# A transformer layer on eight cores: softmax division moved from ScalarE to VectorE, barriers between stages removed

## The edit

The three inner `flush()` calls of a sequence go; one stays at its end. Where a barrier gave the order, waits on semaphores stand now: on the Q and K columns of the head pair, on the V tile of each value matmul, and at the loads of `wob` and `crow4`, whose space was in use before. To fit all stages in PSUM, the transposes and V in p1 have one buffer each instead of two, and the two Q/K buffers are allocated for p1 and p2a together. In the tail of a block the logarithm and the exponential of its negative on ScalarE give way to a reciprocal on VectorE, and the spread row sums are put in partitions 64 to 127 of the same PSUM bank as the block's result.

```diff
--- before.py
+++ after.py
@@ -227,25 +227,27 @@
     def seq(self, s):
         S, NT = self.S, self.NT
         scA = ExitStack()
+        scQ = ExitStack()
         try:
+            self.psq = [self.ps(scQ, f"psq{s}_{i}", [128, 512], F32)
+                        for i in range(2)]
             with ExitStack() as sc1:
                 qkT = self.sb(sc1, f"qkT{s}", [128, NH * S], BF16)
                 vsb = self.sb(sc1, f"v{s}", [128, NT * NH * 66], BF16)
                 self.p1(s, sc1, qkT, vsb)
-                self.flush()
                 attnT = self.sb(scA, f"attnT{s}", [128, DC * S], BF16,
                                 side="right")
                 self.p2a(s, sc1, qkT, vsb, attnT)
-                self.flush()
+            scQ.close()
             with ExitStack() as sc2:
                 x1 = self.sb(sc2, f"x1_{s}", [128, NT * D], F32)
                 self.p2b(s, sc2, attnT, x1)
-                self.flush()
                 scA.close()
                 self.p3(s, sc2, x1)
-                self.flush()
+            self.flush()
         finally:
             scA.close()
+            scQ.close()
 
     def p1(self, s, sc1, qkT, vsb):
         S, NT, NQB = self.S, self.NT, self.NQB
@@ -269,10 +271,8 @@
                 stat6 = self.sb(sca, f"st6_{s}", [128, 12], F32)
                 mv = self.sb(sca, f"mv_{s}", [128, 2], F32)
                 rstd = self.sb(sca, f"rs_{s}", [128, 1], F32)
-                ptr = [self.ps(sca, f"ptr{s}_{i}", [128, 1024], BF16)
-                       for i in range(2)]
-                psv = [self.ps(sca, f"psv{s}_{i}", [128, 1024], F32)
-                       for i in range(2)]
+                ptr = [self.ps(sca, f"ptr{s}_0", [128, 1024], BF16)] * 2
+                psv = [self.ps(sca, f"psv{s}_0", [128, 1024], F32)] * 2
                 b_u1 = self.s_u1.n
                 b_tr = self.s_tr.n
                 b_ev = self.s_u1T.n
@@ -281,7 +281,7 @@
 
                 def plan_v(t):
                     sl = t % 2
-                    w_ev2 = b_vev + t - 1 if t >= 2 else 0
+                    w_ev2 = b_vev + t if t >= 1 else 0
                     w_u1T = b_ev + t + 1
 
                     def _vmm(e, t=t, sl=sl, w=v_wv, w2=w_ev2, wu=w_u1T,
@@ -358,7 +358,7 @@
                                         mv[:, 0:1], rstd[:, 0:1],
                                         ALU.subtract, ALU.mult)
                          .then_inc(self.s_u1.h, 1)))
-                    w_ev = b_ev + t - 1 if t >= 2 else 0
+                    w_ev = b_ev + t if t >= 1 else 0
                     v_tr = self.s_tr.inc()
 
                     def _tr(e, sl=sl, w=v_u1, w2=w_ev):
@@ -391,8 +391,9 @@
                 t1b = [self.sb(scb, f"t1b{s}_{i}", [128, 512], F32)
                        for i in range(2)]
                 t2b = self.sb(scb, f"t2b{s}", [128, 512], F32)
-                psq = [self.ps(scb, f"psq{s}_{i}", [128, 512], F32)
-                       for i in range(2)]
+                psq = self.psq
+                self.qkT_base = self.s_qkT.n
+                self.vev_base = b_vev
                 b_qk = self.s_qk.n
                 b_rope = self.s_rope.n
                 b_qkT = self.s_qkT.n
@@ -462,18 +463,13 @@
 
     def p2a(self, s, sc1, qkT, vsb, attnT):
         S, NQB = self.S, self.NQB
-        qkT_done = self.s_qkT.n
-        v_done = self.s_vev.n
         with ExitStack() as sc:
             PT = self.sb(sc, f"PT{s}", [128, 4 * 512], BF16)
             lrow = [self.sb(sc, f"lr{s}_{i}", [1, 512], F32) for i in range(2)]
             rb = [self.sb(sc, f"rb{s}_{i}", [64, 512], F32) for i in range(2)]
             pss = [self.ps(sc, f"pss{s}_{i}", [128, 1024], F32) for i in range(2)]
-            pso = [self.ps(sc, f"pso{s}_{i}", [65, 512], F32) for i in range(2)]
-            psb = [self.ps(sc, f"psb{s}_{i}", [64, 512], F32) for i in range(2)]
-
-            self.add("tensor", lambda e, w=qkT_done, w2=v_done: (
-                e.wait_ge(self.s_qkT.h, w), e.wait_ge(self.s_vev.h, w2)))
+            posb = [self.ps(sc, f"po{s}_{i}", [128, 512], F32) for i in range(2)]
+            pso = posb
 
             pending = None
 
@@ -484,8 +480,11 @@
                     wmask = msk_done.get(j, 0)
                     w_exp = exp_done[j // 2]
 
+                    wv = self.vev_base + j + 1
+
                     def _pv(e, h=h, qb=qb, j=j, K=K, sl4=sl4, sigma=sigma,
-                            we=w_exp, wm=wmask, i_hqb=i_hqb):
+                            we=w_exp, wm=wmask, i_hqb=i_hqb, wv=wv):
+                        e.wait_ge(self.s_vev.h, wv)
                         e.wait_ge(self.s_exp.h, we)
                         if wm:
                             e.wait_ge(self.s_msk.h, wm)
@@ -504,32 +503,28 @@
 
             def plan_tail(h, qb, i_hqb):
                 w_pv = self.s_pvmm.n
-                c1 = self.s_ch.inc()
-                self.add("scalar", lambda e, sl=i_hqb % 2, w=w_pv, c1=c1: (
+                self.add("scalar", lambda e, sl=i_hqb % 2, w=w_pv: (
                     e.wait_ge(self.s_pvmm.h, w),
                     e.copy(lrow[sl][:, :], pso[sl][64:65, :])
-                     .then_inc(self.s_ch.h, 1),
-                    e.wait_ge(self.s_ch.h, c1),
-                    e.activation(lrow[sl][:, :], lrow[sl][:, :], AF.Ln)
                      .then_inc(self.s_lrow.h, 1)))
                 v_l = self.s_lrow.inc()
                 w_rec = self.s_norm.n - 1 if i_hqb >= 2 else 0
                 self.add("tensor", lambda e, sl=i_hqb % 2, w=v_l, w2=w_rec: (
                     e.wait_ge(self.s_lrow.h, w),
                     e.wait_ge(self.s_norm.h, w2) if w2 else None,
-                    e.matmul(psb[sl][0:64, :], self.ones[0:1, 0:64],
-                             lrow[sl][:, :], start=True, stop=True)
+                    e.matmul(posb[sl][64:128, :], self.ones[0:1, 0:64],
+                             lrow[sl][:, :], start=True, stop=True,
+                             skip_group_check=True)
                      .then_inc(self.s_bc.h, 1)))
                 v_bc = self.s_bc.inc()
-                self.add("scalar", lambda e, sl=i_hqb % 2, w=v_bc: (
-                    e.wait_ge(self.s_bc.h, w),
-                    e.activation(rb[sl][:, :], psb[sl][0:64, :], AF.Exp,
-                                 scale=-1.0).then_inc(self.s_rstd.h, 1)))
-                v_e = self.s_rstd.inc()
                 dst = attnT[(h % 2) * 64:(h % 2) * 64 + 64,
                             (h // 2) * S + qb * 512:(h // 2) * S + qb * 512 + 512]
-                self.add("vector", lambda e, sl=i_hqb % 2, d=dst, w=v_e: (
-                    e.wait_ge(self.s_rstd.h, w),
+                c1 = self.s_ch.inc()
+                self.add("vector", lambda e, sl=i_hqb % 2, d=dst, w=v_bc, c1=c1: (
+                    e.wait_ge(self.s_bc.h, w),
+                    e.reciprocal(rb[sl][:, :], posb[sl][64:128, :])
+                     .then_inc(self.s_ch.h, 1),
+                    e.wait_ge(self.s_ch.h, c1),
                     e.tensor_mul(d, pso[sl][0:64, :], rb[sl][:, :])
                      .then_inc(self.s_norm.h, 1)))
                 self.s_norm.inc()
@@ -552,8 +547,13 @@
                         kcol = (2 * (h // 2) + 1) * S
                         hb = 64 * (h % 2)
 
+                        w_head = (self.qkT_base + (2 * (h // 2) + 2) * NQB
+                                  if (qb == 0 and pl == 0) else 0)
+
                         def _smm(e, qb=qb, j0=j0, sl2=sl2, wf=w_free,
-                                 qcol=qcol, kcol=kcol, hb=hb):
+                                 qcol=qcol, kcol=kcol, hb=hb, wh=w_head):
+                            if wh:
+                                e.wait_ge(self.s_qkT.h, wh)
                             if wf:
                                 e.wait_ge(self.s_exp.h, wf)
                             for jj in (j0, j0 + 1):
@@ -617,10 +617,12 @@
             wob = self.sb(sc, f"wob{s}", [128, DC * D], BF16)
             xr = [self.sb(sc, f"xr{s}_{i}", [128, D], F32) for i in range(2)]
             psw = [self.ps(sc, f"psw{s}_{i}", [128, 1024], F32) for i in range(2)]
+            pv_all = self.s_pvmm.n
             for c in range(DC):
-                self.add("sync", lambda e, c=c: e.dma_start(
-                    out=wob[:, c * D:(c + 1) * D], in_=self.wo_b[c])
-                    .then_inc(self.s_ldw2.h, 16))
+                self.add("sync", lambda e, c=c, wp=pv_all if c == 0 else 0: (
+                    e.wait_ge(self.s_pvmm.h, wp) if wp else None,
+                    e.dma_start(out=wob[:, c * D:(c + 1) * D], in_=self.wo_b[c])
+                    .then_inc(self.s_ldw2.h, 16)))
                 self.s_ldw2.inc(16)
             v_wo = self.s_ldw2.n
             b_x1 = self.s_x1.n
@@ -689,9 +691,11 @@
             rsB = [self.sb(sc, f"rsB{s}_{i}", [128, 1], F32) for i in range(2)]
             rows = self.sb(sc, f"rows{s}", [1, 2 * D + 64], F32)
             crow4 = self.sb(sc, f"crow4_{s}", [1, 4 * D], F32)
```

(8 more changed lines are left out.)

## The program it belongs to

```python
# x: (32, 2048, 1024) f32; 16 heads of 64; 8 experts of width 64
h = layernorm(x)
q, k, v = split(h @ W_qkv.T)                  # per head
q, k = rope(q), rope(k)
scores = where(causal, q @ k.T / 8, -inf)
x = x + (softmax(scores) @ v) @ W_o.T
u = layernorm(x)
z = layernorm(u) * ln_g + ln_b
probs = softmax(batchnorm(mean_over_sequence(z)) @ Wr + br)
idx = argmax(probs); gate = probs[idx]        # one expert per sequence
x = x + gate * (relu(z @ W_down[idx] + b_down[idx]) @ W_up[idx] + b_up[idx])
```

## Baseline

| what | before |
|---|---|
| median of 3 runs | 6710.8 us |
| profiled execution | 6739.28 us, span 6737.8 us (cores 6691.8 to 6737.8) |
| busy: TensorE, ScalarE, GpSimd, VectorE | 65%, 30%, 21%, 21% of the span |
| stretch 1000 to 1200 us (attention, sequence 1) | TensorE 165.53 us, ScalarE 110.42, GpSimd 16.09, VectorE 9.57 |
| granted TensorE clock in that stretch | 0.50 |
| granted clock at 500 to 620 us (Q, K and rope) | 0.92 |
| in that stretch | TensorE 74.17 us, GpSimd 96.77, VectorE 48.91 |
| exponential of a pair, 128x1024 | 1113 ns, x1280 |
| VectorE multiply at the end of a block, 64x512 | 683 ns, x256 |

### Its profile

The page is one execution under the profiler, slowest core; times in us unless marked ns, Lnnn a source line. Parts: engine busy times, 40 slices in busy tenths (PEclk is TensorE's granted clock), DMA queues, the critical chain, the costliest instruction groups (busy, mean ns, idle before and its releaser), DMA issues. The chain is left out here.

```text
span 6737.8 us, 45330 instructions; the slowest of 8 cores (6691.8 to 6737.8 us)
## 1 busy us (share of the span) xinstructions
PE 4380.5 (65%) x11412; PEld 1079.3 (16%) x11412; DVE 1397.0 (21%) x2305; ACT 2021.1 (30%) x2503; POOL 1428.8 (21%) x1736
## 2 busy tenths in 40 slices
PE   0266888884346788887335688888534678888833
PEld 0121111111122111112012211111201211111210
DVE  1242000013434100002334300000343420000134
ACT  0002555530000455551000055555000025555300
POOL 0045000002317200000332700000123540000033
PEclk9997555555579555556558855555656975555555
DMA  5310000010121000001021000000102100000101
GB/s 144 106 33 11 0 0 0 1 44 22 50 72 24 2 0 0 0 0 66 0 91 41 16 0 0 0 0 5 61 9 101 30 8 0 0 0 0 53 13 59
DMA packets 151770, 180.38 MB, mean 27 GB/s; under 512 B 89951, under 2 KB 110559, under 8 KB 151015
## 3 DMA queue, kind: packets, MB, share of 16 engines
q1 hardware_dynamic: 151532, 177.48, 8.2%
HBM read 133.41 MB, written 44.04 MB: 26 GB/s over the span
## 5 line engine op out<-in xcount | busy, mean ns | idle before, releaser
L578 ACT ACTIVATE PT<-pss,ecol_s 128x1024 bf16<-128x1024 f32 x1280 | 1424.2, 1113 | 946.6 <-PE pss L560 942.2
L560 PE MATMUL pss<-qkT 64*128 64x512 bf16 x2560 | 1318.9, 618 | 34.2 <-PEq L68 34.2
L494 PE MATMUL pso<-PT,v 128*65 128x512 bf16 (+3 forms) x2560 | 1200.5, 565 | 15.8 <-POOL PT L593 15.8
L593 POOL TENSOR_SCALAR_AFFINE_SELECT PT<-PT 128x128 bf16<-128x128 bf16 x1024 | 274.9, 292 | 3168.5 <-ACT PT L578 3167.7
L520 PE MATMUL psb<-lr,ones_s 1*64 1x512 f32 x512 | 494.9, 1068 | 588.6 <-ACT lr L513 588.6
L533 DVE TENSOR_TENSOR attnT<-pso,rb 64x512 bf16<-64x512 f32 x256 | 174.9, 683 | 3307.1 <-ACT rb L526 3307.1
L426 PE MATMUL psq<-u1T,wqk 128*128 128x512 bf16 x2048 | 481.2, 378 | 223.9 <-DVE t1b L439 223.9
L783 PE MATMUL psz<-t,ones_s 128*1 128x512 f32 x256 | 228.6, 1047 | 488.9 <-DVE t L775 488.9
L452 POOL TENSOR_TENSOR t2b<-qks,ropeB_s 128x512 f32<-128x512 f32 x256 | 324.7, 1269 | 697.1 <-DVE t1b L439 660.6
L369 PE MATMUL ptr<-ident_s,u1b 128*128 128x128 bf16 x512 | 63.8, 304 | 620.7 <-DVE u1b L357 620.7
L494 PEld LDWEIGHTS pso<-PT,v 128*65 128x65 bf16 x2560 | 273.8, 140 | 1131.0 <-issue 1097.6
(11 more groups left out here) (97 smaller groups left out, 2555.1 us busy)
## 6 DMA issues: line engine op xcount, KB each, us to landing
xb<-x SPq DMA_DIRECT2D x64, 512.0 KB, 3.5
xr<-x SPq DMA_DIRECT2D x64, 512.0 KB, 3.5
out<-x2o SPq DMA_DIRECT2D x64, 512.0 KB, 2.6
wqk<-wqk_b SPq DMA_DIRECT2D x64, 256.0 KB, 2.9
cbuf_f<-wqk SPq DMA_DIRECT2D x16, 512.0 KB, 4.4
wvb<-wv_b SPq DMA_DIRECT2D x32, 256.0 KB
wob<-wo_b SPq DMA_DIRECT2D x32, 256.0 KB
wqk_b<-cbuf_b SPq DMA_DIRECT2D x16, 256.0 KB, 2.8
```

What stands on the lines that cost most here:

```text
L494: e.matmul(pso[i_hqb % 2][0:65, sigma:512], vsb[:, j * NH * 66 + h * 66: j * NH * 66 + h * 66 + 65], PT[:, sl4 * 512 + sigma: sl4 * 512 + ...
L560: e.matmul(pss[sl2][:, (jj % 2) * 512: (jj % 2) * 512 + 512], qkT[hb:hb + 64, kcol + jj * 128: kcol + (jj + 1) * 128], qkT[hb:hb + 64, qco ...
L578: e.activation(PT[:, slot0 * 512: slot0 * 512 + 1024], pss[sl2][:, :], AF.Exp, bias=self.ecol[:, 1:2], scale=0.125) \
L593: e.affine_select(PT[:, col:col + 128], PT[:, col:col + 128], pattern=[[1, 128]], compare_op=ALU.is_ge, fill=0.0, base=0, channel_multipli ...
```

## On the chip

New time over old: 0.970, so faster.

The kernel takes 6506.78 us (median of 10 runs) against 6711.86 us before (10 runs). The ratio is 0.970, 95% interval 0.9679 to 0.9721: 205 us, or 3.0%, less. All runs compared here are of the faster of the chip's two states. The profiled executions show the same: spans of 6486.0 to 6515.1 us by core, against 6691.8 to 6737.8 us.

The account below looks back on a forecast made before the run. TensorE was taken to bound the attention stage, at granted clock 0.50. From 6711 us, 184 us for the logarithm and 36 us for barriers left 6491 us, put at 6500 us for small losses, range 6450 to 6565.

Parts of the forecast that it names:

- Logarithm off the path: End of each of 256 attention blocks: removing the 0.63 us logarithm and 0.09 us hand-over from TensorE's wait saves 184 us.
- The second exponential gives nothing: Block tail: ScalarE's second exponential runs beside the next score matmuls, so removing it gives nothing.
- The reciprocal on VectorE is hidden: Block tail: even at six times the 0.68 us multiply, VectorE needs under 5 us; its buffer is wanted after about 8.
- Barriers, 36 us: Gaps before first scores and first output projection: about 4 and 5 us saved, together 4 x 9 = 36 us.
- The single buffers cost nothing: First stage: single buffers cost nothing, since VectorE's own order already frees them in time.
- The added waits on V: 2560 value matmuls: 0.1 us per added wait would cost 256 us, giving about 6750 us; 0.43 us matmuls should cover it.
- The clock stays at 0.50: Attention: TensorE's granted clock stays 0.50, since 15 us stretches without a gap did not raise it.

## Review

### Why the prediction was right

The forecast was 6500 us (6450 to 6565); measured were 6507 us. The main cause of the 205 us is the one it named, and it gives 184 us of them: in attention TensorE works in program order at 1.2 GHz, and at the end of each of the 256 blocks it waits for ScalarE. The logarithm stood in that wait, between the copy of the row sums and the one-row matmul that spreads them. Taking it out shortened every block by 0.72 us. That the total came within 7 us is partly luck: the forecast left out the third barrier (6.4 us gained) and a wait that the single buffers bring (5.9 us lost), and these cancel.

- **Logarithm off the path, 184 us.** Right in mechanism and size. With the tail changed alone the kernel took 6535.5 us against 6719.6 us beside it, ratio 0.9723. The block periods fell from 7.59, 11.50, 15.42 and 19.30 us to 6.87, 10.78, 14.69 and 18.57 us, and 256 x 0.72 is 184 us. The page seemed to say 208 us (the wait fell from 588.6 to 380.1 us), but 24 us of that only moved into the busy time of the value matmuls.
- **The second exponential gives nothing.** Right. A kernel in which ScalarE does the logarithm and the exponential, both behind the one-row matmul, took 6501 us, the same as with the reciprocal within the noise. What counts is the order, not which engine divides. The Trainium skill ("ScalarE: Activation LUTs", "What it computes") advises VectorE's reciprocal over ScalarE's for accuracy; no run here tried ScalarE's. Between VectorE's reciprocal and ScalarE's logarithm and exponential behind the one-row matmul, the runs show no difference in time.
- **The reciprocal on VectorE is hidden.** Right, though it was put at up to six times the multiply without a row. It takes 3359 ns on 64x512, 4.9 times the multiply's 683 ns, and with the multiply 4.0 us of the shortest block's 6.87 us. The Trainium skill ("VectorE: DVE Perf Modes", "First, the fixed hardware budget") describes reciprocal as an iterative divide with a repeat count of 8. It states no time; that reciprocal is the slower one agrees with the trace, by the factor of 4.9. Behind the last block it is hidden only because the weight load is now issued before it: with the barriers kept, the way from the last block to the output projection took 10.5 us more per core, 2.6 us a sequence, which is the reciprocal's time less the exponential's.
- **Barriers, 36 us.** Right for the two boundaries it counted, incomplete as a sum. The way into attention gave 4.7 us a sequence (4 forecast) and the way out 4.8 us (5 forecast), 38 us in all. The third barrier, between the output projection and the second norm, had no term; its removal gave 1.6 us a sequence. Yet everything but the tail's arithmetic gave only 25 us as a kernel (ratio 0.9962, 0.9936 to 0.9988), since the single buffers took some 6 us back and, in its one trace, the time before the first transpose was 14 us longer: 38 + 6 - 6 - 14 is 24. Much of what looked like barrier idle was another wait: 8.70 us before the first scores became 7.50 us before the first value matmul, for masks behind the last rope work on GpSimd; and the output projection still waits for its weights.
- **"The single buffers cost nothing."** This step failed. The argument, that VectorE's order frees the buffer in time, holds while each V tile has the next tile's transposes ahead of it. The last V tile has none: it waits 1.48 us for the copy, 5.9 us per core. With two buffers each put back, the wait is gone and the stage is back at 640 us, from 644 to 648 us. The two pairs of buffers and the two Q/K banks fit together, so the saving of space wasn't needed.
- **The added waits on V.** The strongest way to end slower was that each of 2560 waits costs 0.1 us; it was held unlikely, since a matmul of 0.43 us should cover a wait. The outcome was right, the reason only in part. A kernel with one wait per sequence took 6500 us with the same block periods. But the last, short value matmul of a block was not covered and did start 0.1 us later; what hides this is ScalarE, whose copy of the row sums starts only behind its exponential of the next pair, in 98% of the tails.
- **The clock stays at 0.50.** Right: 0.50 in attention with TensorE busy 177 of 200 us, as with 166 before. The Trainium skill ("TensorE: Matmul & The Clock Gate", "What's actually happening") says that the default is the lower clock and that activity releases it; in this attention, with TensorE 88% busy, it was not released. Why not, no run here shows.

Not settled: the time before the first transpose was 261 us in the trace before and 266 to 275 us in those of the six changed kernels, though its code (weight conversion) is untouched. It was 268 us also with the tail changed alone, where all barriers stand, so the removal of barriers can't be its whole cause. With one trace of the kernel before, it can't be told whether that trace was a lucky one; some 5 to 14 us of the stages' sum hang on it.

### What to carry to other kernels

Where an engine works in program order, ask of each operation whether it stands between the last producer and the instruction that the engine waits for; an operation that can be done as well after a broadcast (here the logarithm, after the row was spread) belongs behind it. Measure the gain by the period between starts, not by the fall of an idle column, since an added wait can move time between "busy" and "idle". Where the next wait in line is that of another engine in program order, as with the copy behind the exponential here, look there for the next gain; no run here tried it. Give each barrier a term of its own: it is worth only the gap to the next wait that takes its place. And an argument from steady state has to be tried on the first and the last tile.

### What the runs showed of the hardware

- VectorE's reciprocal on 64x512 f32 from PSUM takes 3359 ns, against 683 ns for a two-input multiply of that shape (changed kernel).
- ScalarE reads partitions 64 to 127 of a PSUM bank and writes 0 to 63 at the usual price: 594 ns for an exponential of 64x512 (kernel with only the barriers gone), against 590 ns with equal partitions (kernel before).
- Semaphore waits that had long been met, one before each of 2560 value matmuls, delayed only the last, short one of a block, by 0.1 us. This moved some 25 us between "busy" and "idle" and cost no time (6499.6 us without them, 6506.8 us with them).
- A core's granted clock can stay lower through a stage where others, or the same core in another sequence, hold it. In the changed kernel, on one core, the output projection took 65.9 us in one sequence (granted clock 0.94) and 77.9 us in another (0.77), the first stage 161.2 and 171.0 us (0.84 and about 0.67 in its later part). In the profiled execution of the kernel before, one core had three projections of 78 to 79 us, against 66 us on others: 37 of the 43 us by which its span exceeds that of core 0.
